# Covariance attention on one core: stores moved from SyncE's queue to GpSimd's

**Trace summary.** How to read it: one execution, slowest core, us unless ns; L and a number is a source line. 1 busy time by engine, 2 the same in 40 slices (tenths; PEclk the granted TensorE clock), 3 DMA queues, 4 the chain that set the end, 5 groups by cost and what they waited for, 6 DMA issues and landing times.

```text
span 1298.6 us, 18620 instructions
## 1 busy us (share of the span) xinstructions
PE 1026.0 (79%) x7392; PEld 341.6 (26%) x7392; DVE 573.6 (44%) x603; ACT 343.7 (26%) x458; POOL 321.9 (25%) x143
## 2 busy tenths in 40 slices
PE   5897978859888696787968859788796787968884
PEld 1223222322322222222222212222222222222221
DVE  1253644516455253353535515455253353535533
ACT  1232322213232131232313213232231232312243
POOL 0031322303222031221312203222031221312247
PEclk9899998989999899899999979999899899999998
DMA  9999999999999999999999999999999999999988
GB/s 391 422 384 426 425 426 426 425 426 422 426 426 426 426 398 426 412 405 426 426 426 409 404 426 397 426 410 407 426 386 426 414 404 425 426 426 419 408 372 370
DMA packets 73996, 538.20 MB, mean 414 GB/s; under 512 B 8224, under 2 KB 8384, under 8 KB 8384
## 3 DMA queue, kind: packets, MB, share of 16 engines
q1 hardware_dynamic: 73728, 536.90, 99.7%
q10 hardware_dynamic: 192, 0.13, 0.0%
HBM read 268.57 MB, written 268.44 MB: 414 GB/s over the span
## 4 chain that ended last, share of the span: by engine, by line
issue 59%; POOL 17%; DMA 11%; PE 8%; DVE 3%; ACT 1%; POOLq 0%; SPq 0%; DVEq 0%; ACTq 0%
POOL ring L242 17%; DMA out_dram<-ring 6%; DMA ring<-in_x_dram 5%; PE ps_out L303 4%; DVE ring L446 3%; PE ps_t L261 2%; PE ps_y L278 1%; PE ps_s L268 1%; ACT t_sb L367 1%; DVE tT L437 0%; POOLq L241 0%; PE ps_s L316 0%; POOLq L111 0%; PE ps_s L310 0%; ACT t_sb L389 0%
## 5 line engine op out<-in xcount | busy, mean ns | idle before, releaser
L446 DVE SCALAR_TENSOR_TENSOR ring<-ps_out,weights_sb,ring 128x1024 f32<-128x1024 f32 x376 | 468.7, 1273 | 269.8 <-PE ps_out L303 268.6
L242 POOL TENSOR_TENSOR ring<-ring,shift 128x1024 f32<-128x1024 f32 x120 | 282.5, 2354 | 944.4 <-ACT shift L382 944.4
L303 PE MATMUL ps_out<-y_sb,v_sb 32*128 32x512 f32 x2048 | 349.5, 666 | 129.2 <-DVE ring L446 95.5
L261 PE MATMUL ps_t<-ring,weights_sb 128*32 128x512 f32 x2048 | 261.9, 620 | 81.2 <-DMA ring<-in_x_dram 73.5
L278 PE MATMUL ps_y<-ring,weights_sb 128*32 128x512 f32 x2048 | 289.8, 645 | 0.0
L437 DVE STREAM_TRANSPOSE tT<-t_sb 128x512 f32<-128x512 f32 x128 | 91.2, 713 | 396.9 <-ACT t_sb L367 370.6
L367 ACT ACTIVATE t_sb<-ps_t,weights_sb 128x512 f32<-128x512 f32 x128 | 88.0, 687 | 455.3 <-PE ps_t L261 455.3
L303 PEld LDWEIGHTS ps_out<-y_sb,v_sb 32*128 32x128 f32 x2048 | 102.5, 190 | 376.5 <-DVE ring L446 290.9
L268 PE MATMUL ps_s<-tT 128*128 128x129 f32 x1024 | 152.8, 293 | 29.9 <-DVE tT L437 29.9
L382 ACT ACTIVATE shift<-ps_out,weights_sb 128x1024 f32<-128x1024 f32 x120 | 133.7, 1114 | 128.1 <-PE ps_out L303 128.1
L268 PEld LDWEIGHTS ps_s<-tT 128*128 128x128 f32 x1024 | 128.1, 196 | 145.3 <-issue 73.3
(11 more groups left out here) (24 smaller groups left out, 44.8 us busy)
## 6 DMA issues: line engine op xcount, KB each, us to landing
ring<-in_x_dram SPq DMA_DIRECT2D x256, 1024.0 KB, 20.0
out_dram<-ring SPq DMA_DIRECT2D x256, 1024.0 KB, 18.6
weights_sb<-in_weights_dram ACTq DMA_DIRECT2D x1, 98.0 KB, 5.3
w_sb<-in_w_wT_dram ACTq DMA_DIRECT2D x1, 32.0 KB, 5.7
```

The source lines that it names most:

```text
L242: pool.tensor_tensor(block_x, block_x, shift_of(image, n, r), ALU.add).then_inc(shift_added, 1)
L261: mm = pe.matmul(ps_t[q * IC:(q + 1) * IC, :], theta_sb[:, k, :], chunk(image, n, k, q), start=(k == 0), stop=(k == KB - 1))
L303: mm = pe.matmul(ps_out[:, k, c, :], v_sb[rows, bass.ts(k, P)], y_sb[rows, n % 2, :], start=True, stop=True)
L446: dve.scalar_tensor_tensor(out=block_x, in0=ps_out[:, k, :, :], scalar=w_bias[:, k:k + 1], in1=block_x, op0=ALU.add, op1=ALU.add).then_inc ...
```

**Timings so far.**

- time, median of 3 runs: 1298.92 us (1297.34 to 1301.91)
- the profiled execution's own time: 1300.55 us
- its span: 1298.6 us
- TensorE busy: 1026.0 us (79%)
- VectorE busy: 573.6 us (44%)
- ScalarE busy: 343.7 us (26%)
- GpSimd busy: 321.9 us (25%)
- DMA: 538.20 MB, mean 414 GB/s; 99.7% share of the 16 DMA engines on SyncE's queue
- issue to landing, median: load of a unit 20.0 us, store 18.6 us

**Computes.**

```python
g_x = jnp.einsum('ic,bcm->bim', g_w, xf) + g_b[None, :, None]
t = jnp.einsum('ic,bcm->bim', theta_w, xf) + theta_b[None, :, None]
mu = jnp.mean(t, axis=-1)
sigma = jnp.einsum('bim,bjm->bij', t, t) / m - mu[:, :, None] * mu[:, None, :]
sigma = sigma / math.sqrt(ic)                      # ic = 32
attn = jax.nn.softmax(sigma, axis=-1)
y = jnp.einsum('bij,bjm->bim', attn, g_x)
w_y = jnp.einsum('ci,bim->bcm', w_w, y) + w_b[None, :, None]
return (w_y + xf).reshape(b, c, h, w)
```

**Modification.** GpSimd now issues the stores of the first 15 images, each as soon as its blocks are added, after its own addition of the tile; its loop over images is unrolled. SyncE issues all loads, each once the store from its slot has landed, and then the stores of the last image, which have semaphores of their own. The load lag of four and the fixed order between loads and stores are gone.

```diff
--- before.py
+++ after.py
@@ -33,11 +33,6 @@
     LOADS_A_CYCLE = CYCLE * UNITS // SLOTS
     CYCLES = IMAGES // CYCLE
 
-    REFILLS = IMAGES * UNITS - SLOTS
-
-
-    LOAD_LAG = 4
-
     LAG = 2
     LAST = TILES - 1
     assert KB == 2 and HALVES == 2 and CYCLES * CYCLE == IMAGES - 1 and CYCLE * UNITS % SLOTS == 0
@@ -67,6 +62,8 @@
 
     def rounds(image, n, r):
         return count(image, TILES * ROUNDS, n * ROUNDS + r)
+
+    LAST_IMAGE = CYCLES, 0
 
     def is_last(image):
         return type(image[0]) is int and image == (CYCLES, 0)
@@ -155,6 +152,7 @@
 
         x_loaded = [sem(f"x_loaded{s}") for s in range(SLOTS)]
         stored = [sem(f"stored{s}") for s in range(SLOTS)]
+        last_stored = [sem(f"last_stored{u}") for u in range(UNITS)]
         weights_loaded = sem("weights_loaded")
         zeroed = sem("zeroed")
         ident_ready = sem("ident_ready")
@@ -195,35 +193,24 @@
                 s = slot(image, n, k)
                 sp.dma_start(ring[:, s], x_blocks[number(image), :, k, bass.ts(n, TILE)]).then_inc(x_loaded[s], 16)
 
-            def store(u):
-                image, n, k = unit(u)
-                s = slot(image, n, k)
-                if k == 0:
-                    sp.wait_ge(out_added, FREE + dve_blocks(image, n) + ROUNDS)
-                else:
-                    sp.wait_ge(shift_added, FREE + act_blocks(image, n) + len(act_rounds(image)))
-                    if not is_last(image):
-                        sp.wait_ge(out_added, FREE + dve_blocks(image, n) + DVE_BLOCKS)
-                sp.dma_start(out_blocks[number(image), :, k, bass.ts(n, TILE)], ring[:, s]).then_inc(stored[s], 16)
-
-            def refill(u):
+            for u in range(SLOTS):
+                load(u)
+            for u in range(IMAGES * UNITS - SLOTS):
 
                 image, n, k = unit(u)
                 sp.wait_ge(stored[slot(image, n, k)], marks(image, n, k))
                 load(u + SLOTS)
 
-            for u in range(SLOTS):
-                load(u)
-            refilled = 0
-            for u in range(IMAGES * UNITS):
-                store(u)
-                catch_up = u % UNITS == UNITS - 1 or u == REFILLS - 1
-                free = u + 1 if catch_up else u + 1 - LOAD_LAG
-                while refilled < min(free, REFILLS):
-                    refill(refilled)
-                    refilled += 1
+            for n in range(TILES):
+                for k in range(KB):
+                    made, blocks = (shift_added, act_blocks) if k else (out_added, dve_blocks)
+                    sp.wait_ge(made, FREE + blocks(LAST_IMAGE, n) + ROUNDS)
+                    sp.dma_start(out_blocks[IMAGES - 1, :, k, bass.ts(n, TILE)], ring[:, slot(LAST_IMAGE, n, k)])\
+                        .then_inc(last_stored[n * KB + k], 16)
             for s in range(SLOTS):
-                sp.wait_ge(stored[s], 16 * ((IMAGES * UNITS - 1 - s) // SLOTS + 1))
+                sp.wait_ge(stored[s], 16 * (((IMAGES - 1) * UNITS - 1 - s) // SLOTS + 1))
+            for u in range(UNITS):
+                sp.wait_ge(last_stored[u], 16)
 
         @block.gpsimd
         def _(pool):
@@ -234,17 +221,29 @@
 
             pool.memset(shift[:], 0.0).then_inc(shift_added, FREE)
 
-            def add_shift(image):
+            def add_shift(image, n, r):
+                block_x = ring[:, slot(image, n, 1), bass.ts(half_of(1, r), PAIR)]
+                pool.wait_ge(wy_copied, FREE + act_blocks(image, n) + r + 1)
+                pool.tensor_tensor(block_x, block_x, shift_of(image, n, r), ALU.add).then_inc(shift_added, 1)
+
+            def store(image, n, k):
+                s = slot(image, n, k)
+                if k == 0:
+                    pool.wait_ge(out_added, FREE + dve_blocks(image, n) + ROUNDS)
+                else:
+                    pool.wait_ge(shift_added, FREE + act_blocks(image, n) + ACT_BLOCKS)
+                    pool.wait_ge(out_added, FREE + dve_blocks(image, n) + DVE_BLOCKS)
+                pool.dma_start(out_blocks[number(image), :, k, bass.ts(n, TILE)], ring[:, s]).then_inc(stored[s], 16)
+
+            for i in range(IMAGES - 1):
+                image = divmod(i, CYCLE)
                 for n in range(TILES):
-                    for r in act_rounds(image):
-                        block_x = ring[:, slot(image, n, 1), bass.ts(half_of(1, r), PAIR)]
-                        pool.wait_ge(wy_copied, FREE + act_blocks(image, n) + r + 1)
-                        pool.tensor_tensor(block_x, block_x, shift_of(image, n, r), ALU.add).then_inc(shift_added, 1)
-
-            with pool.Fori(0, CYCLES) as c:
-                for j in range(CYCLE):
-                    add_shift((c, j))
-            add_shift((CYCLES, 0))
+                    add_shift(image, n, 0)
+                    for k in range(KB):
+                        store(image, n, k)
+            for n in range(TILES):
+                for r in range(ROUNDS):
+                    add_shift(LAST_IMAGE, n, r)
 
         @block.tensor
         def _(pe):
```

**Estimate beforehand.** The prediction took DMA traffic to bound the kernel and summed 1298.9 - 2 (first boundary) - 7 (later dips) to about 1290 us, range 1273 to 1322 us.

**After the run.** About level: a run takes 0.47% less time than it did.

| | before | after |
|---|---|---|
| time, median of 6 runs | 1298.13 us (1297.03 to 1301.91) | 1292.57 us (1291.35 to 1296.64) |
| ratio, with 95% interval | | 0.9953 (0.9932 to 0.9974) |
| profiled execution, time and span | 1300.55 and 1298.6 us | 1292.84 and 1290.9 us |
| DMA mean over the span | 414 GB/s | 417 GB/s |
| GpSimd busy | 321.9 us | 454.0 us |

The change made the kernel 5.6 us faster. Of the 454.0 us in which GpSimd now counts as busy, 132.5 us are the issuing of its stores. These are rows of the page of the changed kernel: the slices and the addition that answer to the earlier trace rows, the new group of GpSimd's stores, and the issues with their median time to landing. L227 is the addition that was L242; L194 and L236 are the load and the new store.

The account below looks back on a forecast made before the run.

Parts of the forecast that it names:

- 2 us won at the first image boundary: Where stores begin at 60.91 us and the first load follows at 72.80 us, 2 us were expected back.
- 7 us at the later ones: In the scattered dips between, taken as starving at image boundaries, 7 of about 21 us were expected back.
- The bound: Whole kernel: DMA traffic binds, 425 to 426 GB/s in fast stretches; 538.2 MB at 426 GB/s would take 1263 us.
- The rival in which GpSimd's queue lowers that rate by 1%: GpSimd's stores, interleaved with loads without order, cost 13 us, giving about 1312 us; slower by over 0.3% had chance 0.34.
- Cost on GpSimd: Two more stores to issue per tile fit: the addition takes 2354 ns, a tile lasts about 10 us.
- Loads that trail the stores by four: On SyncE's one queue, loads trail stores by four; letting them start once their slot's store landed would refill dips.
- Starving at every boundary: The scattered dips, about 21 us, were taken to be the same starving at image boundaries as at 60 to 90 us.
- The tail keeps nearly all its loss: At the end, SyncE still stores the last image in the old order, so 345 GB/s from 1240 to 1260 us stays.

**Why the prediction was right, and which of its reasons failed.**

The changed kernel takes 1292.57 us against 1298.13 us (ratio 0.9953, 0.9932 to 0.9974), a gain of 5.6 us. The prediction said 1290 us, with 2 us won at the first image boundary (where one image's stores end and the next one's begin) and 7 us at the later ones.

**The main cause.** The gain is one of order. Before, SyncE issued loads and stores in one fixed order with waits for landings between them: the first store of an image stood behind the loads into the slots of the image before, each of which waited for a landing, and the next load stood behind the first five stores. Now GpSimd issues a store as soon as its blocks are added, SyncE issues a load whenever a store has landed, and the stock of queued stores reaches over the boundary, with a load released every 5.0 us. The second queue by itself is no gain: with all the old waits put back on two queues the kernel took 1315.26 us, 1.3% more than before. Of these waits the one at the boundary weighs most. With it alone put back into the changed kernel, and GpSimd's additions not held up by it, the kernel took 1302.45 us (1.0045 of the kernel before, against 0.9953), about 12 us more than without it.

**The bound.** That the kernel is held by its DMA traffic, and the rate at the top does not change, was right: 425 to 427 GB/s in the full slices of both traces. The rival in which GpSimd's queue lowers that rate by 1% did not come.

**Cost on GpSimd.** That two more issues per tile fit was right: 552 ns each, and the addition still takes 2352 ns.

**Loads that trail the stores by four.** The prediction put the gain down to this above all, and no run bears that out. With the trailing loads alone put back into the changed kernel, it took 1296.44 us (0.9991, 0.9976 to 1.0007) and still moved 512.30 MB by 1220 us: about 3 of the 12.1 us that the changed kernel was ahead by then. With at most five stores under way put back alone it took 1296.06 us and moved 512.43 MB, 2.6 us. Nor is a shorter lag a gain as such: on the one queue, a lag of two units took 1343.81 us and one of eight 1388.65 us. What the trailing cost in the kernel before stays open: at the boundary at 456 us one of its two dips (328 to 385 GB/s from 472 to 477 us) ends the stretch without a load.

**Starving at every boundary.** The prediction took the dips for the same starving at all image boundaries. The traces don't show that. From 120 to 450 us the kernel before passed four boundaries with the same order, and moved 140.41 MB against 140.57 MB of the changed kernel. 4.50 of the 5.17 MB won by 1220 us, or 10.6 us, came after 450 us. By then the 16 parts of one transfer finished up to 8.5 us apart, against 2.4 us at 127 us. A landing is that of the last part, so this fits waits for landings that get dearer, but it is an inference.

**The sizes.** At the first boundary (60 to 90 us) 381 GB/s rose to 399, 0.53 MB or 1.2 us. Up to 120 us, however, four of the kernels tried are the same program, and in these 30 us they moved 11.96 to 12.80 MB against 11.43 MB before: 1.2 to 3.2 us. So the forecast of 2 us lies within what chance does there. From 90 to 1220 us the gain was the rest of the 12.1 us, some 10.9 us, not 7.

**The end.** "The tail keeps nearly all its loss" was the step that failed in size. The loss grew by 4.4 us: from 1240 to 1260 us the engines moved 262 GB/s instead of 345. SyncE issues the last image's stores in the old order, but when they can begin is set by the last load. That load now waits for a store that takes 34.85 us to land, and then shares the engines with the stores. Of the 16 parts of that store 15 had finished by 1209.9 us, and the last did at 1221.3 us. When the load lands at 1231.9 us, hardly a store is left to fill the 14.8 us until the first output of the last image. Holding eight stores back for it made the last load land 4.9 us earlier but starved the engines before it, and the kernel took 1292.24 us, no less. So the sum came near by errors that cancelled, and that is luck: some 12 us won instead of 9, and 4.4 us lost instead of nothing. That leaves 7.7 us by the two profiled spans and 5.6 us by the medians.

**What stays open.** Why the old order on two queues is slower than on one was not taken apart. Part of it is GpSimd's additions being held up by its own waits (for the boundary wait alone, 1307.12 against 1302.45 us). The boundary wait is also longer there: on one queue the first stores of an image went out at 455.66 us, some 4 us after their additions were done (450.23 + 1.27 us), with the wait on two queues at 459.0 us, some 11 us later than the changed kernel's. So the 12 us are its price in the changed kernel. What it cost the kernel before was not measured; from 120 to 450 us it can't have been much, as the whole order cost 0.4 us there, where the wait on two queues cost 4.9 us (138.50 against 140.57 MB). Whether one queue could do as well, with the first stores of an image moved ahead of the last catch-up loads, was not tried.

**What to carry to other kernels.**

When loads wait for stores and stores for results, an order fixed in one issuing engine makes every wait hold up both kinds; look at the stretch where one kind has nothing to issue, here the image boundary, and ask what is still queued then. The same stretch can cost nothing early in a run and something later, so compare several of them. Freed stores fill such stretches in the middle of a run, but they also go ahead of the last loads, so look at what is left to overlap with the last dependent computation. Bytes moved by a fixed time tell such a gain from the part that is given back later, where the total time mixes them, but an equal amount does not show an equal cause: look at where in time it was lost, and at how much identical stretches scatter. A parameter like the lag, which sets both the depth of the queue and the order, is no clean test of either.

**What the hardware showed that was not expected.**

In the changed kernel two queues shared the 16 DMA engines evenly, though some six stores were under way in one and two loads in the other (30.3 and 10.6 us to landing, one of each every 5.0 us). A load landed 10.6 us after its issue (20.0 before, in one queue with the stores) and a store after 30.3 us (18.6 before), at the same total of 426 GB/s; at the end a store took 34.85 us, the time of seven stores at the 5.0 us between two landings, while a load beside it took 10.57 us. With the stores held back, the same last load took 5.53 us, about half. The Trainium skill, page "DMA: Bandwidth & Descriptors", section "Queues, rings and completion order", states that each DMA engine goes round-robin between the queues that it has work for, packet by packet; the trace agrees, by these landing times. Part of the 34.85 us is one part that lags: 15 of the store's 16 parts had finished 23.5 us after the issue, the last one 11.4 us later. Here the kind of transfer with few requests under way got through fast, and the one with the long queue paid for it.

The same page gives, in its section "Bandwidth", 425 GB/s for loads of 16 MB issued from GpSimd. This trace has another mix, stores of 1 MB from GpSimd beside loads from SyncE, and reached the same rate: 425 to 427 GB/s over both queues.

The parts of one transfer finish far apart. In the kernel before, with all transfers on SyncE's queue, it was 2.4 us from the first to the last of the 16 at 127 us and 8.5 us at 450 us. In the changed kernel it was 13.2 us for the store that landed at 454.7 us and 3.0 us for a load next to it. The end of the changed kernel shows it too. Of the last store that GpSimd issued, 15 parts had finished by 1240.4 us and the last did at 1246.6 us, and between these times the rate stood at 25 to 33 GB/s. All 16 engines move 426 GB/s, one of them 26.6, so a single engine was still at work, some 6 us behind the others. Why it lags, and whether the lag is what makes the waits of the kernel before dear, no run tested.
